# Attention splits its weight pieces over two blocks, all token rows are scattered ahead of it, expert rows load from block 9, and a send waits for one count per tile

**Profile.** One profiled execution on the slowest core, in us unless ns is written; L12 is line 12 of the kernel. 1 busy time (PEld: TensorE's weight loads), 2 busy tenths in 40 slices (PEclk: granted clock), 3 DMA queues, 4 the chain that ended last, 5 costly groups with the idle time before them and its releaser, 6 DMA issues.

```text
span 445.4 us, 9584 instructions
## 1 busy us (share of the span) xinstructions
PE 369.1 (83%) x2421; PEld 297.8 (67%) x2430; DVE 272.4 (61%) x899; ACT 226.1 (51%) x716; POOL 231.5 (52%) x203
## 2 busy tenths in 40 slices
PE   4399848899888987666945999999999999999980
PEld 1233738888888554444744888888888888888760
DVE  5699799987877425555735455555555555555530
ACT  1456773777876543333422455555555555555530
POOL 3646424777773025543713455547374656554663
PEclk9589896999999999999979899999999999999995
DMA  8842031344544025655454455646475566564653
GB/s 262 283 166 72 0 93 51 121 133 154 173 140 147 1 60 167 192 189 165 146 164 143 66 96 96 104 83 107 82 113 93 100 97 101 93 105 85 104 60 35
DMA packets 43399, 51.71 MB, mean 116 GB/s; under 512 B 6278, under 2 KB 37000, under 8 KB 43368
## 3 DMA queue, kind: packets, MB, share of 16 engines
q0 software_dynamic: 13888, 19.30, 24.2%
q1 hardware_dynamic: 27488, 30.21, 23.9%
q10 hardware_dynamic: 1992, 1.85, 1.3%
HBM read 27.86 MB, written 23.48 MB: 115 GB/s over the span
## 4 chain that ended last, share of the span: by engine, by line
PE 50%; DVE 17%; issue 11%; POOL 8%; ACT 6%; DMA 5%; SPq 1%; POOLq 0%; DVEq 0%; ACTq 0%
PE bank L1129 14%; PE bank L1131 13%; PE bank L1130 13%; POOL rstd L702 3%; PE bank L1253 3%; DMA xn<-x 3%; POOL slot_x L684 3%; PE bank L1271 3%; DVE xn L802 2%; ACT junk L487 2%; DMA ex<-slot_x 2%; DVE xst L780 2%; DVE qk_spk L1000 2%; DVE exT_l L969 2%; ACT gact L532 1%
## 5 line engine op out<-in xcount | busy, mean ns | idle before, releaser
L731 POOL DMA_INDIRECT out<-ey,dest x71 | 109.5, 1542 | 88.9 <-DMA out<-ey,dest 35.6
L1031 DVE TENSOR_TENSOR hid<-gact,bank 128x256 f32<-128x256 f32 x71 | 29.8, 420 | 77.9 <-ACT gact L532 77.9
L684 POOL DMA_INDIRECT slot_x<-xn,pos x64 | 63.2, 987 | 26.0 <-issue 22.8
L1129 PE MATMUL bank<-ew,exT_h 128*128 x142 | 63.1, 444 | 5.4 <-DVE exT_l L969 5.4
L1129 PE MATMUL bank<-w_h,xT_h 128*128 128x256 f32 x192 | 57.8, 301 | 1.2 <-DVE xT_l L810 0.9
L1130 PE MATMUL bank<-ew,exT_h 128*128 x142 | 57.0, 401 | 0.0
L532 ACT ACTIVATE gact<-bank 128x256 f32<-128x256 f32 x71 | 27.2, 383 | 58.1 <-PE bank L1131 58.1
L1131 PE MATMUL bank<-ew,exT_l 128*128 x142 | 56.7, 399 | 0.0
L1130 PE MATMUL bank<-w_l,xT_h 128*128 128x256 f32 x192 | 55.1, 287 | 0.0
L1131 PE MATMUL bank<-w_h,xT_l 128*128 128x256 f32 x192 | 55.0, 286 | 0.0
L487 ACT ACTIVATE junk<-bank 128x256 bf16<-128x256 f32 x96 | 35.9, 380 | 27.5 <-PE bank L1131 27.2
(11 more groups left out here) (202 smaller groups left out, 901.9 us busy)
## 6 DMA issues: line engine op xcount, KB each, us to landing
ex<-slot_x SPq DMA_DIRECT2D x71, 130.0 KB, 2.5
ew_f<-experts SPq DMA_DIRECT2D x24, 256.0 KB, 3.2
xo<-x SPq DMA_DIRECT2D x16, 256.0 KB, 3.1
out<-xo SPq DMA_DIRECT2D x16, 256.0 KB, 2.3
xn<-x SPq DMA_DIRECT2D x6, 512.0 KB, 12.2
out<-ey,dest POOLq DMA_INDIRECT x71, 3.8
xn<-x SPq DMA_DIRECT2D x4, 256.0 KB, 3.7
w_f<-w_all ACTq DMA_DIRECT2D x1, 1024.0 KB, 7.5
```

What stands on the lines that cost most here:

```text
L684: pool.indirect_dma_start(slot_x, bass.IndirectOffsetOnAxis(ap=pos[:, k, t:t + 1], axis=0), xn[:, t, :], None).then_inc(s[done], 16)
L731: pool.indirect_dma_start(out, bass.IndirectOffsetOnAxis(ap=dest[:, j:j + 1], axis=0), ey[:, j % 4, :], None, compute_op=ALU.add).then_inc ...
L1031: v.tensor_tensor(hid[:, m % 2, :], gact[:, m % 2, :], h_ps[m % 2][:, F:2 * F], ALU.mult).then_inc(s["hid_done"], 1)
L1129: mm(dst, a_h, b_h, start=first, stop=False)
```

**Starting point.**

| what | value |
|---|---|
| median of 3 runs | 446.23 us (444.5 to 446.79) |
| the profiled execution: time, span | 447.23 us, 445.4 us |
| TensorE matmuls | 369.1 us busy, 83% |
| VectorE, ScalarE, GpSimd | 272.4, 226.1, 231.5 us busy |
| mean granted TensorE clock | 0.951 of full |
| scatter of a token tile (L684) | x64, mean 987 ns |
| send of an expert tile (L731) | x71, mean 1542 ns |
| loads of a piece, of x, of expert rows; store of a block | 3.2, 3.1, 2.5; 2.3 us to landing |

**Task.**

```python
xn = layernorm(x)                      # x: 2 x 2048 x 256 float32
x = x + attention(xn) + moe(xn)        # both read the same xn

def attention(xn):                     # 16 heads of 16
    Q, K, V = (spike(ln(xn @ W.T + b) - 1.0) for W, b in (q, k, v))
    attn = 16 - (q_sum + k_sum - 2 * Q @ K.T) + log_pe_bias
    o = spike((attn * scale) @ V - 0.5)
    return spike(ln(o @ Wo.T + bo) - 1.0)

def moe(xn):                           # 8 experts, top 2
    scores, idx = top_k(softmax(xn @ router.T), 2); scores /= scores.sum()
    # each chosen expert: h = xn @ up (256 -> 512)
    # y = (silu(h[:256]) * h[256:]) @ down (256 -> 256), weighted by its score
```

**Modification.**

- The ten pieces of the attention are numbered from block 0. ScalarE splits the upper half in block k, and VectorE the lower half in block k + 1; SyncE still loads the piece in its iteration k.
- GpSimd scatters all 32 token tiles ahead of its attention loop; the pads go in blocks 0 to 6.
- The buffer of expert rows no longer shares its place with the pieces' buffer, and rows 0 to 3 are loaded in SyncE's iteration 9, without waiting for the last piece. Rows 4 to 7 are issued ahead of and between the last three stores.
- VectorE works out gates and targets of tiles 0 to 3 in its blocks 12 to 15.
- A send reads one count per tile. It is 16 where the tile is not its expert's first, and 16 x (j // 4 + 2) where it is; for lower rounds 16 is added in a register. The zero rows behind the output are written by two transfers per semaphore.

Left out of the diff: the shape of `landed`, the final wait of SyncE (16 more), and the constant table's column `rounds`, which holds 16 x (j // 4 + 1).

```diff
@@ -46,10 +46,9 @@
 RING = 4
 JUNK = 4
 FREED, FREED_MORE = 14, 22
-SCATTERED = 26
 LATE_PIECES = {6 + 3 * k: POOL_PIECES + k for k in range(6)}
-ATTENTION_PIECES = {1 + k: POOL_PIECES + 6 + k for k in range(PIECES - POOL_PIECES - 6)}
-FIRST_ROWS = 14
+ATTENTION_PIECES = {k: POOL_PIECES + 6 + k for k in range(PIECES - POOL_PIECES - 6)}
+FIRST_ROWS = 9
 def near_blocks(a):
@@ -179,25 +178,21 @@
         rc = put("rc", [P, route_const.shape[1]])
         put = place_in(r_q + 4 * NT * E * 4 + NT * E * 2)
         first_f = put("first_f", [P, SLOT_TILES])
-        landed_w = put("landed_w", [P, SLOT_TILES, 4], I32)
-        assert (SLOT_TILES * 5 + 32) * 4 <= 3 * E * NT * 4
+        assert SLOT_TILES <= 3 * E * NT
         r_a = max(ends[r_q], ends[r_v])
         put = place_in(r_a)
         w_h = put("w_h", [P, KC, G3 * D], F32R)
         w0_r = place_in(r_a + KC * G3 * D * 4)("w0_r", [P, G3 * D])
         w_l = put("w_l", [P, KC, G3 * D], F32R)
-        r_e = r_a + 2 * KC * G3 * D * 4
         ew_f = put("ew_f", [P, 2, PW])
-        ex = place_in(r_e)("ex", [P, 4, ROW])
-        assert ends[r_e] >= ends[r_a]
         put = place_in(r_a)
         gact = put("gact", [P, 2, F])
         hid = put("hid", [P, 2, F])
         hidT_h = put("hidT_h", [P, 2, KC, P], F32R)
         hidT_l = put("hidT_l", [P, 2, KC, P], F32R)
         ey = put("ey", [P, 4, D])
-        r_b = ends[r_e]
+        r_b = ends[r_a]
         put = place_in(r_b)
         xT_h = put("xT_h", [P, RING, KC, P], F32R)
         xT_l = put("xT_l", [P, RING, KC, P], F32R)
@@ -207,6 +202,7 @@
         put = place_in(r_b)
         exT_h = put("exT_h", [P, 2, KC, P], F32R)
         exT_l = put("exT_l", [P, 2, KC, P], F32R)
+        ex = put("ex", [P, 4, ROW])
         banks = [ctx.enter_context(nc.psum_tensor(f"bank{i}", [P, 512], F32)) for i in range(8)]
@@ -356,20 +352,23 @@
                 if a >= 4:
                     sp.wait_ge(out_done[a % 4], 16 * (a // 4))
                 sp.dma_start(xo[:, a % 4, :, :], x_pairs[:, a, :, :]).then_inc(x_back[a % 4], 16)
-                if a + 1 in ATTENTION_PIECES:
-                    load_late(ATTENTION_PIECES[a + 1])
+                if a in ATTENTION_PIECES:
+                    load_late(ATTENTION_PIECES[a])
                 if a >= 3:
                     store_block(a - 3)
                 if a == FIRST_ROWS:
+                    sp.wait_ge(s["half_summed"], 1)
                     sp.wait_ge(s["scattered"], 16 * TOPK * (NT - FREED_MORE))
                     sp.wait_ge(s["pads_done"], 16 * PC)
-                    sp.wait_ge(s["piece_l"], PIECES - POOL_PIECES)
                     for j in range(4):
                         load_tile(j, j)
-            for a in range(NB - 3, NB):
-                store_block(a)
-            for j in range(4, 8):
-                load_tile(j, j % 4)
+            load_tile(4, 0)
+            load_tile(5, 1)
+            store_block(NB - 3)
+            load_tile(6, 2)
+            store_block(NB - 2)
+            load_tile(7, 3)
+            store_block(NB - 1)
             with sp.Fori(0, QUADS - 2) as i:
                 for u in range(4):
                     load_tile(i * 4 + (8 + u), u)
@@ -544,7 +543,7 @@
             def keep_y(j, m, stored):
                 act.wait_ge(s["down_done"], j + 1)
                 act.wait_ge(s["gate_set"], j + 1)
-                act.wait_ge(y_out[m % 4], 16 * (stored + 1) if num(stored) else stored * 16 + 16)
+                act.wait_ge(y_out[m % 4], 16 * (stored + 2) if num(stored) else stored * 16 + 32)
                 nc.scalar.activation(ey[:, m % 4, :], y_ps[m % 2], ACT.Copy, scale=gate[:, m % 4:m % 4 + 1]).then_inc(s["ey_done"], 1)
             def expert(j, m, i):
@@ -690,9 +689,11 @@
             pool.wait_ge(s["placed"], 1)
             pool.wait_ge(s["gates_set"], 1)
-            for t in range(SCATTERED):
-                pool.wait_ge(s["proj_done"], G3 * (t + LEAD))
+            for t in range(NT):
+                pool.wait_ge(s["proj_done"], G3 * min(t + LEAD, NT - 2))
                 scatter(t)
+            pool.wait_ge(s["pads_placed"], 1)
+            pool.wait_ge(s["pads_marked"], 32)
             def out_rstd(a):
@@ -703,31 +704,35 @@
             for a in range(NB):
                 out_rstd(a)
-                if a < NT - SCATTERED:
-                    scatter(SCATTERED + a)
-                elif a == NT - SCATTERED:
-                    pool.wait_ge(s["pads_placed"], 1)
-                    pool.wait_ge(s["pads_marked"], 32)
-                if 0 <= a - (NT - SCATTERED) < PC:
-                    scatter_pad(a - (NT - SCATTERED))
+                if a < PC:
+                    scatter_pad(a)
             for u in range(4):
-                pool.dma_start(out[B * N + u * P:B * N + (u + 1) * P, :], pad_row[:, 0:D]).then_inc(y_out[u], 16)
+                for half in range(2):
+                    rows = B * N + u * P + half * (P // 2)
+                    pool.dma_start(out[rows:rows + P // 2, :], pad_row[0:P // 2, 0:D]).then_inc(y_out[u], 16)
             pool.wait_ge(s["landed_set"], 1)
+            later = [pool.alloc_register(f"later{u}") for u in range(4)]
+
             def landings_before(j, n):
                 _, counts = nc.values_load_multi_w_load_instructions(
-                    landed[0:1, j:j + n, :].rearrange("p j r -> p (j r)"), engines=[mybir.EngineType.Pool],
+                    landed[0:1, j:j + n], engines=[mybir.EngineType.Pool],
                     min_val=16, max_val=16 * (SLOT_TILES // 4 + 2))
+                for u in range(1, n):
+                    pool.reg_add(later[u], pool.to_reg(counts[u]), 16)
                 return counts
-            def send(j, counts):
+            def send(j, count, count_later):
+
                 pool.wait_ge(s["dest_done"], j + 1)
                 pool.wait_ge(s["ey_done"], j + 1)
-                for r in range(4):
-                    pool.wait_ge(y_out[r], counts[r])
+                for r in range(j % 4, 4):
+                    pool.wait_ge(y_out[r], count)
+                for r in range(j % 4):
+                    pool.wait_ge(y_out[r], count_later)
                 pool.indirect_dma_start(out, bass.IndirectOffsetOnAxis(ap=dest[:, j:j + 1], axis=0),
                                         ey[:, j % 4, :], None, compute_op=ALU.add).then_inc(y_out[j % 4], 16)
@@ -737,7 +742,7 @@
                 if j % 4 == 0:
                     n = min(4, SLOT_TILES - j)
                     counts = landings_before(j, n)
-                send(j, counts[j % 4 * 4:j % 4 * 4 + 4])
+                send(j, counts[j % 4], later[j % 4])
         @block.vector
@@ -958,11 +963,11 @@
                 settled()
                 step(v.tensor_reduce(first_f[:, :], owner_w[:, :, :], axis=AXX, op=ALU.max))
                 settled()
-                for r in range(4):
-                    step(v.tensor_scalar(landed_w[:, :, r], first_f[:, :], float(P * (7 - r)), None, ALU.add))
-                settled()
-                v.tensor_scalar(landed[:, :, :], landed_w[:, :, :], 9, 4, ALU.logical_shift_right,
-                                ALU.logical_shift_left).then_inc(s["landed_set"], 1)
+                step(v.tensor_tensor(first_f[:, :], first_f[:, :], tile_start, ALU.is_equal))
+                settled()
+                step(v.tensor_tensor(first_f[:, :], first_f[:, :], rounds, ALU.mult))
+                settled()
+                v.tensor_scalar(landed[:, :], first_f[:, :], 16.0, None, ALU.add).then_inc(s["landed_set"], 1)
             def keep_exl(j, m):
                 dve.wait_ge(s["exh_set"], j + 1)
@@ -1051,7 +1056,8 @@
                 hidden(j, m)
                 if not (num(j) and j >= SLOT_TILES - 2):
                     keep_exl(j + 2, m + 2)
-                row_places(j, m, i + 1)
+                if not early(j, 4):
+                    row_places(j, m, i + 1)
                 if not early(j, 1):
                     keep_hidl(j - 1, m - 1)
@@ -1092,10 +1098,12 @@
                     out_variance(a - 2)
                 if a >= 3:
                     add_x(a - 3)
-                if a in ATTENTION_PIECES:
-                    piece_lower(ATTENTION_PIECES[a], ATTENTION_PIECES[a])
+                if a - 1 in ATTENTION_PIECES:
+                    piece_lower(ATTENTION_PIECES[a - 1], ATTENTION_PIECES[a - 1])
                 if a >= 2:
                     spike_out(a - 2)
+                if a >= NB - 4:
+                    row_places(a - (NB - 4), a - (NB - 4), 1)
             for j in range(2):
                 keep_exl(j, j)
             out_variance(NB - 2)
@@ -1103,7 +1111,6 @@
             spike_out(NB - 2)
             hidden(0, 0)
             keep_exl(2, 2)
-            row_places(0, 0, 1)
             out_variance(NB - 1)
             add_x(NB - 2)
             spike_out(NB - 1)
```

(9 more changed lines are left out.)

**After the run.** Run time went down by 5.2%.

The changed kernel takes 422.61 us (median of 4 runs, 421.92 to 423.49) against 446.29 us before. The ratio is 0.9477, 95% interval 0.9443 to 0.9511: 23.7 us, or 5.2%, faster.

The account below looks back on a forecast made before the run. TensorE was taken as the bound except for stalls in the attention and at the border to the experts. 446.2 - 13 (attention) - 13 (border) = 420, said as 421 us, 8 times in 10 between 414 and 430.

Parts of the forecast that it names:

- The attention's loop: Attention blocks with a piece: VectorE waits for ScalarE's half; splitting over two blocks takes 5.34 us to 3.8-4.2, minus 13 us.
- the room that GpSimd gets: Attention blocks: the moved scatters leave GpSimd more room, named with the fall to about 3.8 to 4.2 us per block.
- The scatters now ahead of the attention: Before the attention: twelve scatters cost about 15 us of GpSimd's time where it is idle; nothing counted for them.
- The limit after it: Attention: TensorE bounds the stretch except for stalls, with 3.75 us of work in a 5.34 us block.
- The feared late landing of pieces: Attention: piece loads land too late for ScalarE, blocks stay at 5.34 us; with other effects 448 us, slower 0.02.
- The border to the experts: Waits for expert rows of 5.4 and 4.7 us plus 4.6 us of low clock vanish with earlier loads; minus 13 net.
- gave 2 us back: Border: 2 us taken back, since the first up projection still follows the last block's VectorE work.
- The counts: Expert loop: one count per send instead of four gains nothing, perhaps some tenths of a microsecond in the tail.
- the tail: End of the kernel: perhaps some tenths of a microsecond gained from one count per send.

Follow-up runs that it names:

- the same kernel with iteration 9: The changed kernel with gates and targets of expert tiles 0 to 3 worked out at their old place, in the first expert tiles: 424.2 us, ratio 0.9494.

**Why the prediction was right in its total and wrong in one term.**

**The attention's loop: right, and the larger half.** The prediction said that VectorE waits for ScalarE's half of the piece of the same block, which ScalarE reaches only after the next block's squares, and that splitting a piece over two blocks takes 13 us away. From the first to the last threshold of the attention the time fell from 67.0 to 54.4 us, by 12.6 us. With only the pieces moved, that stretch took 55.4 us and the kernel 436.8 us instead of 446.5; this is the main cause of the gain. With only the scatters moved it stayed at 67.0 us and the kernel at 445.9 us, so the room that GpSimd gets, which the prediction also named, is worth 1.0 us at most (55.4 less 54.4). The scatters now ahead of the attention cost nothing, as forecast: with them alone moved, the first threshold still started at 155.9 us. The 0.6 us by which it came later in the changed kernel are not theirs; with the pieces alone moved it was 0.8 us later.

**The limit after it: right, with a rest.** TensorE was named as the next bound. It is busy 51.4 of 54.0 us in the attention. The feared late landing of pieces is there in part: ScalarE waits 11.2 us for their loads. It reaches TensorE as 2.7 us of waits for a threshold, 2.2 of them in one wait behind a store that took 5.4 us to land, and the low clock behind this wait (0.59 for 4.0 us) costs 1.6 us more.

**The border to the experts: right in mechanism, a little over in size.** The prediction took two waits for rows (5.4 and 4.7 us) and the low clock behind them (4.6 us) as lost, gave 2 us back, and rounded 12.7 up to 13. From the last threshold to the last result the time fell by 11.9 us: TensorE's waits for rows by 9.9 us (10.5 to 0.6), its busy time by 4.3 us, as the clock stays up, and 2.3 us came back as other idle time. Of these, the last threshold takes 0.85 us, and lower halves of expert rows on VectorE, which TensorE awaits for 6.2 us in all instead of 5.4, take 0.8; the rest is not assigned. The mechanism is shown in both halves: with tiles 4 to 7 loaded behind the stores the kernel took 430.6 us, 8.0 more, with a wait of 5.8 us; with rows 0 to 3 loaded in iteration 14 it took 429.4 us against 424.2 for the same kernel with iteration 9. Single undos do not add up, as each leaves the others in place.

On the clock, the trace agrees with the Trainium skill's page "TensorE: Matmul & The Clock Gate", section "HAM oscillation — how this bites in real kernels", that an array which idles for a DMA runs its next matmuls at the lower clock. Behind the waits of 5.4, 4.7 and 5.8 us the granted clock was 0.59 to 0.61 over the next 4 to 7 us, a mix of the levels of 1.2 and 2.4 GHz; behind the 2.2 us wait in the attention, at whose root stands a late load too, it was 0.59 over 4.0 us. Behind the longest wait left at the border, 1.4 us, it stayed at 1.00, as it did before the change in attention blocks whose waits lasted up to 1.7 us. With the lost clock the first three waits cost 8.3, 6.4 and 8.6 us (5.4 + 0.41 x 7.1, 4.7 + 0.41 x 4.2, 5.8 + 0.39 x 7.2).

**The counts: wrong in size.** The prediction said that one count per send instead of four gains nothing, perhaps some tenths, since the expert loop stays on TensorE. Put back alone, four counts cost 3.0 us (425.6 against 422.6). The step that failed is the reading that an engine off the bound costs nothing. At the start of the sends GpSimd reads the counts of four tiles after the last store has landed. Sixteen values took it 4.9 us and four took 1.5; the first send began at 232.5 us instead of 229.5, ScalarE waited 3.3 us for the buffer of tile 0, and the last result came 1.6 us later (412.5 against 410.9 us). At the end the last group's values are read ahead of three sends that follow each other closely, and the last one began 2.5 us after its result instead of 0.7. The first cost hardly showed in the kernel before, where the expert tiles themselves were late: ScalarE waited only 0.8 us for a buffer. The early border made it visible.

**The sum.** 446.2 - 13 - 13 gave 420, and 421 was said; measured 422.6. In the spans of the profiled executions: 12.6 for the attention, 11.9 for the border and 1.4 behind the last result, less 0.6 up to the first threshold, make 25.3 us, where 26 were summed up; by the medians the gain is 23.7 us. The attention and the border brought 1.5 us less than forecast, and the 1.4 us of the tail, which had been taken as nothing, made up for them. That is luck. There is more of it in the border's 11.9 us: with four counts put back, the stretch from the last threshold to the last result took 201.7 us instead of 199.5, so 2.2 us of the border's gain hang on the edit that was valued at nothing. Without that edit the kernel took 425.6 us, 4.6 over the forecast. How much the counts cost while the border is still late was not run.

**What to carry to other kernels.**

When work for a later stage is split between two engines of a software pipeline (each engine works on parts of neighbouring blocks in turn), let the second engine take its half one step later: it is the wait inside the step that closes a loop over all engines. A chain of waits names who answered last; before shortening that engine, look for who waited ahead of it, here VectorE with 28.1 us on ScalarE. And once the main engine's stall is gone, price the reads of tables and counts ahead of the first and the last transfer, where nothing hides them.

**What the hardware showed beyond that.**

- A store of 256 KB took 2.4 us (median) to land in the attention before and 3.5 us after, at 156 and 165 GB/s on average; one took 5.4 us. The queue, which waits for a store before it goes on, then moved on about every 4 us (loads of x at 209.6, 213.3 and 216.9 us) and lagged behind the engines. Why the stores took longer was not tested.
- GpSimd needed about 0.23 us for each count that it took over from the table, beside a read of 0.5 and 1.3 us ahead of them: before the first send, four counts were there after 1.5 us and sixteen after 4.9.
